# Weighings of full units grouped in pairs in a fused attention and feed-forward layer: six blocks a group in place of eight

## The edit

`blocks` puts units 4 and 5, and 6 and 7, into one block each, and a block that ends with a full unit is placed by the lag of such a unit. Probability tiles are no longer `u % 4`: the eight units wider than 256 take four tiles in turn, and the units of 256 and of 128 have a tile of their own each. ScalarE waits for the last user of the tile it writes. The room for the two short tiles comes from the ring of context pieces, which has 7 places and not 8, and piece 13 is loaded later.

```diff
+    LATE = NKV // 2
...
         self.place_maxima()
+        self.place_probs()
...
             if last > block[0]:
-                at = sum(exps[:self.filled[last] + 1]) / sum(exps) + block_lag
+                at = sum(exps[:self.filled[last] + 1]) / sum(exps)
+                at += block_lag if self.units[last][1] == P * self.units[last][0] else plain_lag
...
-        return [[0], [1, 2, 3], [4], [5], [6], [7], [8], [9, 10, 11]]
+        return [[0], [1, 2, 3], [4, 5], [6, 7], [8], [9, 10, 11]]
...
+    def place_probs(self):
+
+        self.tile, self.weighed, last = {}, {}, {}
+        for g in range(NKV):
+            full = 0
+            for u, (_, _, w) in enumerate(self.units):
+                if w > 2 * P:
+                    tile = full % self.PROBS + (self.PROBS if g >= self.LATE else 0)
+                    full += 1
+                else:
+                    tile = 2 * self.PROBS + (w == P)
+                self.tile[g, u], self.weighed[g, u] = tile, last.get(tile, 0)
+                last[tile] = len(self.units) * g + u + 1
...
-    RING = 8
+    RING = 7
...
+        probs += [place(f"short_probs{n}", [P, HPG, w], F32, at) for n, (w, at) in enumerate(((2 * P, 68 * KB),
+                                                                                                (P, 20 * KB)))]
...
-        r_ring = ring("recip_sb", F32, (30, 32, 34, 36, 26, 28, 24, 8))
-        c_ring = ring("ctx_sb", F32, (128, 130, 132, 134, 68, 70, 44, 46))
-        c_cut = ring("ctxT_low", F32R, (128, 130, 132, 134, 68, 70, 44, 46))
-        c_top = ring("ctxT_high", F32R, (12, 14, 16, 18, 20, 42, 48, 50))
+        r_ring = ring("recip_sb", F32, (30, 32, 34, 36, 26, 28, 24))
+        c_ring = ring("ctx_sb", F32, (128, 130, 132, 134, 44, 46, 42))
+        c_cut = ring("ctxT_low", F32R, (128, 130, 132, 134, 44, 46, 42))
+        c_top = ring("ctxT_high", F32R, (12, 14, 16, 18, 48, 50, 8))
...
-            return probs[u % PROBS + (PROBS if g >= LATE else 0)]
+            return probs[plan.tile[g, u]]
...
-            for n in range(4, RING):
+            for n in range(4, RING + 1):
                 load_piece(n)
...
-            for n in range(9, 14):
+            for n in range(9, 13):
                 load_piece(n)
             store_last()
             store_recip(NKV - 1)
+            load_piece(13)
             wait_context(NKV)
...
-                        if hh == 0:
-                            act.wait_ge(probs_free, NU * g + u + 1)
+                        if hh == 0 and plan.weighed[g, u]:
+                            act.wait_ge(probs_free, PROBS + plan.weighed[g, u])
```

## The computation

```python
q = (x @ Wq.T).reshape(b, t, H, DH).transpose(0, 2, 1, 3)      # H = 32, DH = 16
k = (x @ Wk.T).reshape(b, t, HKV, DH).transpose(0, 2, 1, 3)    # HKV = 8
v = (x @ Wv.T).reshape(b, t, HKV, DH).transpose(0, 2, 1, 3)
q = q * cos + _rotate_half(q) * sin
k = k * cos + _rotate_half(k) * sin
qg = q.reshape(b, HKV, G, t, DH)                               # G = 4, t = 1024
scores = jnp.einsum('bhgtd,bhkd->bhgtk', qg, k) / math.sqrt(DH)
scores = jnp.where(causal[None, None, None], scores, jnp.finfo(jnp.float32).min)
attn = jax.nn.softmax(scores, axis=-1)
ctx = jnp.einsum('bhgtk,bhkd->bhgtd', attn, v)
out = ctx.reshape(b, H, t, DH).transpose(0, 2, 1, 3).reshape(b, t, E)
return out @ Wo.T
```

## Where the time went without the edit

| what | value |
|---|---|
| median of 3 runs | 1364.58 us (1363.79 to 1364.72) |
| profiled execution, own time | 1364.53 us |
| its span | 1362.5 us |
| TensorE matmul busy | 1325.2 us (97%) |
| VectorE busy | 748.1 us (55%) |
| ScalarE busy | 519.2 us (38%) |
| GpSimd busy | 286.8 us (21%) |
| granted TensorE clock, mean | 0.997 of full speed |
| chain that ended last | TensorE 90%, VectorE 6%, issue 3% |

### Profiler output for the unedited kernel

One profiled execution on the slowest core, in us unless ns is written; L12 is line 12 of the kernel. 1 busy time (PEld: TensorE's weight loads), 2 busy tenths in 40 slices (PEclk: granted clock), 3 DMA queues, 4 the chain that ended last, 5 costly groups with the idle time before them and its releaser, 6 DMA issues.

```text
span 1362.5 us, 19574 instructions
## 1 busy us (share of the span) xinstructions
PE 1325.2 (97%) x7017; PEld 877.2 (64%) x7017; DVE 748.1 (55%) x1954; ACT 519.2 (38%) x992; POOL 286.8 (21%) x315
## 2 busy tenths in 40 slices
PE   4899999999999999999999999999999999999999
PEld 3788888888887653333333333334778888788886
DVE  5443534445345778888899999983722222222212
ACT  3322222222212126677777777776211111112111
POOL 1111133134114111333322112112011111111111
PEclk9899999999999999999999999999999999999999
DMA  5212104064012510443234443436560010200100
GB/s 180 94 38 73 63 12 132 22 259 142 2 49 66 117 38 6 71 73 58 52 55 67 85 125 55 67 104 209 196 242 0 31 62 1 93 1 0 62 1 31
DMA packets 95648, 103.28 MB, mean 76 GB/s; under 512 B 50640, under 2 KB 58832, under 8 KB 94784
## 3 DMA queue, kind: packets, MB, share of 16 engines
q1 hardware_dynamic: 92112, 101.68, 27.6%
q10 hardware_dynamic: 3440, 0.36, 0.2%
HBM read 67.08 MB, written 34.41 MB: 74 GB/s over the span
## 4 chain that ended last, share of the span: by engine, by line
PE 90%; DVE 6%; issue 3%; ACT 1%; ACTq 1%; POOLq 0%; DVEq 0%; POOL 0%
PE psum L1858 18%; PE psum L1203 17%; PE psum L1179 9%; PE psum L1832 9%; PE psum L1742 9%; PE psum L1721 8%; PE psum L826 8%; PE psum L463 4%; PE psum L1456 3%; PE psum L340 2%; DVE masked_scores L847 1%; DVE rowmax L841 1%; PE psum L475 1%; PE psum L254 1%; PE psum L244 1%
## 5 line engine op out<-in xcount | busy, mean ns | idle before, releaser
L1891 ACT ACTIVATE probs<-psum 128x512 f32<-128x512 f32 (+1 forms) x608 | 304.7, 584 | 86.1 <-PE psum L1721 83.1
L847 DVE CUSTOM_DVE_ANT_0 masked_scores<-psum,mask 128x128 bf16<-128x128 f32 (+3 forms) x512 | 232.0, 484 | 39.1 <-PE psum L826 35.6
L826 PE MATMUL psum<-k_stack,q_stack 96*128 96x512 bf16 (+3 forms) x768 | 227.8, 328 | 6.6 <-DVE rowmax L847 3.1
L1721 PE MATMUL psum<-q_stack,k_stack 98*128 98x512 bf16 (+1 forms) x608 | 219.6, 371 | 0.3 <-ACT probs L1891 0.3
L841 DVE TENSOR_REDUCE rowmax<-psum 128x1 f32<-128x512 f32 x256 | 175.8, 687 | 5.5 <-PE psum L826 4.6
L1742 PE MATMUL psum<-probs,v_ones 128*32 128x512 f32 (+3 forms) x1536 | 150.6, 494 | 0.4 <-POOL probs L1675 0.4
L1675 POOL TENSOR_SCALAR_AFFINE_SELECT probs<-probs 128x512 f32<-128x512 f32 x128 | 82.0, 641 | 311.9 <-ACT probs L1891 311.9
L2064 DVE SCALAR_TENSOR_TENSOR ffn_hid<-ffn_hid,psum 128x512 f32<-128x512 f32 (+1 forms) x44 | 30.2, 687 | 188.5 <-ACT ffn_hid L1925 188.5
L826 PEld LDWEIGHTS psum<-k_stack,q_stack 96*128 96x128 bf16 x768 | 72.2, 98 | 92.4 <-issue 18.6
L1721 PEld LDWEIGHTS psum<-q_stack,k_stack 98*128 98x128 bf16 x608 | 57.0, 97 | 114.8 <-ACT probs L1891 81.3
L1681 POOL TENSOR_TENSOR ffn_hidL<-ffn_hid,ffn_hidH 128x512 fp32r<-128x512 f32 (+1 forms) x44 | 56.9, 1293 | 337.0 <-ACT ffn_hidH L1931 337.0
(11 more groups left out here) (157 smaller groups left out, 2571.8 us busy)
## 6 DMA issues: line engine op xcount, KB each, us to landing
q_stack<-q_parts SPq DMA_DIRECT2D x90, 128.0 KB, 4.4
q_parts<-parts SPq DMA_DIRECT2D x48, 128.0 KB, 1.8
ffn_x<-L_attn_x SPq DMA_DIRECT2D x4, 1024.0 KB, 6.0
ffn_res<-L_attn_x SPq DMA_DIRECT2D x4, 1024.0 KB, 8.2
x<-ffn_res SPq DMA_DIRECT2D x16, 256.0 KB, 2.1
context<-ctx_out SPq DMA_DIRECT2D x64, 64.0 KB, 2.7
o_res<-x SPq DMA_DIRECT2D x4, 1024.0 KB, 7.0
ctx_sb<-context SPq DMA_DIRECT2D x16, 256.0 KB, 6.7
```

The costliest lines, as they stand in the source:

```text
L826: self.nc.tensor.matmul(self.psum[:, bank, self.columns(n)], self.q[g % SLOTS][0:SROWS, hh, P * qt:P * qt + P], self.k[g % SLOTS][0:SROWS, ...
L847: self.nc.vector.tensor_tensor_reduce(out=self.unused[:, n % plan.SRING, 0:keys], in0=scores, in1=self.mask[:, BANK - keys:BANK], scale=1. ...
L1721: nc.tensor.matmul(st_tile(g, n), k[slot][0:MROWS, P * kt:P * kt + P], q[slot][0:MROWS, hh:hh + together, q0:q0 + w], start=True, stop=Tru ...
L1891: nc.scalar.activation(probs_tile(g, u)[:, hh:hh + together, 0:units[u][2]], st_tile(g, a), ACT.Exp, scale=DH ** -0.5).then_inc(st_free, 1)
```

## Measured

About level: a run takes 0.27% more time than it did.

| | before | after |
|---|---|---|
| median, 8 runs each | 1364.48 us (1363.71 to 1364.72) | 1367.97 us (1367.05 to 1369.16) |
| profiled execution, own time | 1364.53 us | 1367.19 us |
| its span | 1362.5 us | 1365.2 us |

The ratio is 1.0027, 95% interval 1.0016 to 1.0038: slower by 3.5 us, where a time 6.8 us shorter was forecast.

What follows compares the result with a forecast made beforehand. The prediction took TensorE to bound the kernel in attention: 32 blocks saved at 0.22 us give 7.0 us, less 0 to 2 us taken back. It forecast 1357.8 us, from 1355.8 to 1361.6 in 8 cases of 10.

Steps and rivals of the forecast that it cites:

- A block costs 0.20 to 0.23 us to enter and leave, 32 are saved, 7.0 us.: TensorE in attention: about 0.08 us to enter a block of weighings, 0.12 to leave; two fewer in 16 groups save 7.0 us.
- All of it lies on the path that sets the end.: The whole 7.0 us saved lies on TensorE's own path, busy all 28.00 us of a late stretch of attention.
- ScalarE has room, VectorE little, four banks hold more than 2 us if full: 0 to 2 us.: A pair keeps TensorE from feeding both engines about 1.9 us, not 1.0; 0 to 2 us covers this and late loads.
- Nothing else changes in the order.: Not stated; the prediction said only that the products stay the same and time can come only from between them.
- The tiles come free in time.: Probability tiles in attention still come free in time, a pair being placed only some four scores behind its last one.
- Piece 13 may come up to 1 us late, and TensorE has other pieces to multiply.: Piece 13, loaded behind the last reciprocals, may be up to 1 us late; TensorE still has other pieces to multiply.
- The strongest way to the other side: the engines run dry in the pairs and TensorE waits for them, 1367.5 us.: VectorE and ScalarE run dry in 32 pairs; TensorE waits 0.3 us each beyond the gain: 1367.5 us; slower has chance 0.04.
- 1357.8 us, from 1355.8.: Forecast time of the whole kernel and the lower end of its range, 1355.8 to 1361.6 us in 8 cases of 10.

## Afterwards

### Why the prediction was wrong

The prediction said 1357.8 us; the changed kernel took 1367.97 us, against 1364.48 before.

**Main cause.** Pairing the weighings saves TensorE 7.6 us of switches, but it leaves longer unbroken stretches of scores, in which TensorE uses up the free PSUM banks and then goes at the pace of VectorE and ScalarE. Between the first and the last weighing the traces have 17.22 us of these waits against 10.32, 6.9 us more, and 2.1 us more around the transpositions of the row maxima (1.4 for a switch in front of them, 0.7 for one more wait for ScalarE behind them). So this stretch grew by 1.6 us. That pairs are a gain once the two engines are quicker was shown: with row maxima over three quarters of their columns and most exponentials of 512 columns over 384, attention with pairs took 436.77 us and without 442.23; with full work it took 450.90 and 449.28. With the old tiles and ring and this lighter work, the pairs took 4.45 us off attention, and 5.07 us off the whole time (1350.89 against 1355.96 us). The second part of the loss does not come from the pairs: the new tiles, the shorter ring and the moved loads, without any pair, took 1365.61 us against 1364.19; the pairs without them 1366.34 against 1364.55. Of this part the traces show 0.8 us, a longer wait for the down weights of the second feed-forward.

Point by point:

- *A block costs 0.20 to 0.23 us to enter and leave, 32 are saved, 7.0 us.* Right, and slightly low: entering cost 3.06 us less and the blocks with leaving them 4.51 less, 7.57 us in all, 0.24 a block. The Trainium skill, TensorEngine Tiling (Array Packing), Key Properties, says that changing the tiling mode drains TensorE; the trace agrees that the change costs time, 0.1 us in front of a block of 32-column tiles and 0.14 behind it.
- *All of it lies on the path that sets the end.* This step failed. TensorE was busy for 28.00 us of 28 and stayed the engine that sets the end, but it did not go at its own pace, so what it saved it waited: a matmul that starts 50 ns late for want of a bank overlaps with the one before, and its engine shows no idle time. Scores that start 0.49 us apart instead of 0.44 are to be seen only from start to start.
- *ScalarE has room, VectorE little, four banks hold more than 2 us if full: 0 to 2 us.* The term was mis-sized; it is 6.9 us, and with the wait behind the transpositions 7.6, the whole saving. ScalarE's mean load (21.4 of 28 us) says it has room; but while nothing is weighed TensorE makes scores each 0.44 us, and ScalarE is done with their exponentials each 0.49. Its three banks carried that for five scores in the stretch at 700 us; the sixth waited. Waits that end with ScalarE grew from 2.12 to 5.23 us, those that end with VectorE from 7.99 to 10.44. Of the 17.22 us, 14.30 end more than 2 us behind the first matmul after a block, against 4.22 of 10.32 before. That a single weighing every four scores was a break in which both engines caught up is the reading of this; the runs with lighter work, where the pairs' waits fell to 5.86 us, bear it out.
- *Nothing else changes in the order.* Not said, but assumed, and it failed. Before, the transposition stood right behind the weighing of unit 6 and shared its switch; the pair moved that weighing four scores on. It is a matmul of 64 columns' width between ones of 128: each now costs 0.1 us more in front, 1.4 us in all, and in eight of fifteen cases the scores behind it wait 0.09 us for ScalarE, 0.7 us in all; 4.08 us in place of 1.94. Moving it behind the pair took that away (1.84 us), yet the time rose to 1371.5 us: waits for banks reached 21.34 us, the wait for the down weights 2.78 us, and 3.4 us at half clock followed.
- *The tiles come free in time.* Right, and more: the pairs with the four old tiles, the same order, had an attention as long (450.75 us against 450.90). The new tiles, and with them the shorter ring, were not needed.
- *Piece 13 may come up to 1 us late, and TensorE has other pieces to multiply.* Right of the piece, which was scaled 15.75 us behind the last weighing and 15.78 before, and wrong in what was looked at. The down weights were issued 9.56 us behind the last matmul of the projection, not 8.83, and TensorE waited for them 1.93 us and not 1.16. Their load waits for the last store of the projection's result to land; that store was issued at the same distance (1.46 against 1.47 us), so it landed later. With the old tiles, ring and order of loads the distance was 8.3 to 8.8 us in three traces and 9.4 in a fourth, with the new ones 9.6, 9.7, 10.4 and 11.9. That the loads ahead of the store, which came up to 1.4 us later, slow its landing is likely and not shown, and it is not all. Whether the late piece 13 or the shorter ring moves them was not tried apart.
- *The strongest way to the other side: the engines run dry in the pairs and TensorE waits for them, 1367.5 us.* The time came out within 0.5 us of this, and slower had a chance of 0.04. The mechanism was the right one in kind, with one correction: the waits lie mostly in the stretch before a pair (13.98 of 17.22 us end with one) and not behind it. That the number fits so well is in part luck: 32 waits of 0.3 us are 9.6 us, where 6.9 were measured, and the transpositions and the down weights, which the sum left out, made up most of the difference. Nor do 0.3 us "beyond the gain" give 1367.5, but 1374; only 1364.6 - 7.0 + 9.6 = 1367.2 comes near it.
- *1357.8 us, from 1355.8.* The terms do not give either: 7.0 us saved and the middle of 0 to 2 us taken back are 1358.6 us, and 32 blocks at no more than 0.23 us cannot save the 8.8 us of the lower end.

What stays open: the medians differ by 3.5 us and the two traces by 2.7 (1.6 in attention, 0.8 at the down weights, 0.3 in front of the first weighing); the rest lies in executions that have no trace. Without any pair the new tiles, ring and loads lost 1.4 us between medians of ten and thirteen executions, but none in the one that was traced, which was the shortest, though it too had the longer wait, by 0.75 us; four of the ten took 1367.3 to 1368.8 us, and why was not seen.

### What to carry to other kernels

A switch that is saved on the busiest engine is worth its price only if the other engines keep up through the longer stretch that it leaves: compare their time for one bank with the time in which the busiest engine fills one between its blocks, not with their mean load, and read that engine from start to start, for its idle time hides waits of 50 ns. When a schedule is derived from a list, lay the new order beside the old one, for an instruction that shared its neighbour's cost may have lost the neighbour. And when loads are moved in a queue, follow what the transfers behind them wait for up to the first one that an engine needs: here it waited for a store to land, and the issue time of that store had not moved at all.

### What was not expected of the hardware

- A transposition of 64 columns' width between matmuls of 128 costs about as much as a block of 32-column tiles: it starts 0.31 to 0.32 us after the matmul before it, where 0.22 is usual, and the matmul behind it 0.18 us later, 0.12 more than its own 128 columns take. Where that was 0.27 us, the rest was a wait for ScalarE; with lighter work it came once in fifteen and not eight times.
- A matmul that waits for a PSUM bank starts 54 to 59 ns after the instruction of VectorE or ScalarE that frees it is done, and such waits of 0.05 us or a little more leave TensorE's busy time at 28.00 us of 28.
- After a wait of TensorE of 2.78 us and of 4.26 us from start to start (the transposition behind the pair, and the whole change with lighter work) the granted clock fell to 1.2 GHz for 3.4 us, in which matmuls came 0.43 us apart, and 1.6 us were lost in each; after 1.93 us it stayed at 2.4. The length of the last wait does not settle it alone: with the new tiles and no pair it fell as well for 3.4 us, 507.8 us into the kernel, where no start is more than 1.1 us after the one before. The Trainium skill, TensorE: Matmul & The Clock Gate, Part 1: The HAM clock gate, says that the clock has two levels only and that activity sets which; the traces agree, with these two levels and none between. So a late load can cost more than its own wait.
